# A fused RWKV block and cross-attention kernel: a bias folded into the output bias, spare products removed, loads and the last attention reordered

### What does this kernel compute?

```python
# B=8 sequences, T=112 rows, C=512 columns, 32 heads of 16 in the scan, 16 heads of 32 in the attention
# layer 0, for each sequence
xa = ln(x); sx = shifted(xa) - xa
t = tanh((xa + sx * maa_x) @ maa_w1)                  # then five mixes, xw, xk, xv, xr, xg
w = exp(-exp(time_decay + tanh(xw @ decay_w1) @ decay_w2))
r, k, v, g = xr @ Wr.T, xk @ Wk.T, xv @ Wv.T, silu(xg @ Wg.T)
out = einsum(r, faaaa * k * v + s); s = k * v + w * s # scan over the 112 rows
x = x + (group_norm(out) * gn_w + gn_b) * g @ Wo.T
x = x + sigmoid(xr2 @ fWr.T) * (square(relu(xk2 @ fWk.T)) @ fWv.T)
# layer 1: latents = x; keys and values come from the context (375 rows) and the latents
q = latents @ q_w + q_b
k, v = split(concat(context, latents) @ kv_w + kv_b)
attn_out = softmax(mask(q @ k / 32)) @ v
attn_out = attn_out @ out_w + out_b + latents
out = gelu(rmsnorm(attn_out) @ mlp_w1 + mlp_b1) @ mlp_w2 + mlp_b2 + latents
```

### What was edited?

The 12 and 10 spare products that PE ran in period -1 are gone. `v_b` is no longer added when the attention's output is split: a new `value_bias` multiplies it by `out_w` once, in the period of sequence 7, and `out_bias` adds the row to the output bias. The split is then one copy on ACT and one subtract on DVE where each had four. The loads of Wo, fWk, fWr and fWv are issued earlier or in another order. In the last attention the splits of h1 and w1 stand elsewhere in the programs of DVE and ACT.

```diff
             def first_weights():
                 sp.dma_start(W["Wr"], a["wbig"][:, 2]).then_inc(s["wr_loaded"], 16)
...
+                rows_of = a["wbig"][:, 4].rearrange("(h j k) m n -> j m h k n", j=NT, k=NT)
+                for j in range(NT):
+                    for m in range(NT):
+                        p = j * H + m * HT
+                        sp.dma_start(W["Wo"][p:p + HT, :, :], rows_of[j, m]).then_inc(s["wlate_loaded"], 16)
                 norm_vectors(0, "gn_w")
...
                 if i == 0:
-                    block_weight()
+                    tail_weight(1, "wlate_loaded")
                 if i == 1:
-                    tail_weight(1, "wmix_loaded")
-                    tail_weight(2, "wmix_loaded")
+                    tail_weight(3, "wr_loaded")
...
                 if i == 0:
+                    tail_weight(2, "wlate_loaded")
                     norm_vectors(1, "gn_b")
-                if i == 1:
-                    tail_weight(3, "wr_loaded")
...
+            def out_bias():
+                dve.wait_ge(s["ob_loaded"], 16)
+                dve.wait_ge(s["vbo_ready"], 1)
+                v.tensor_tensor(ob_rows[:, :], bank[2][0:T, :], ob_rows[:, :], ALU.add).then_inc(s["ob_ready"], 1)
...
                 gated(a_)
+                out_bias()
                 residual(a_)
...
             def attention_low(b):
                 dve.wait_ge(s["lt_hi_ready"], b + 1)
-                for k in range(NT):
-                    i = v.scalar_tensor_tensor(out=lt_lo[:, k, :], in0=lt[:, k, :], scalar=V["v_b"][:, k:k + 1],
-                                               in1=lt_hi[:, k, :].bitcast(F32), op0=ALU.add, op1=ALU.subtract)
-                i.then_inc(s["lt_ready"], 1)
+                v.tensor_tensor(lt_lo[:, :, :], lt[:, :, :], lt_hi[:, :, :].bitcast(F32), ALU.subtract
+                                ).then_inc(s["lt_ready"], 1)
...
                 group_max(b, 0, 1)
-                if b == B - 1:
-                    h1_low(1, 0, 2)
-                    h1_low(2, 2, 4)
                 group_max(b, 1)
                 if b:
                     rms_start(b - 1)
                 if real(b + 1):
                     mask(b + 1)
+                else:
+                    h1_low(1, 0, 2)
+                    h1_low(2, 2, 4)
+                    w1_low(0, 0, 0)
                 if b:
                     rms_end(b - 1)
-                if b == B - 1:
-                    w1_low(0, 0, 0)
                 group_max(b, 2)
...
             def attention_high(b):
                 act.wait_ge(s["ao_ready"], b + 1)
-                columns(lt_hi, lt, None, "v_b", "lt_hi_ready")
+                c_.copy(lt_hi[:, :, :], lt[:, :, :]).then_inc(s["lt_hi_ready"], 1)
...
                     h1_high(0, 2)
-                    h1_high(2, 4)
                 exps(b, 1)
                 if more:
                     kv_keep(b + 1, 2 if full else 1)
                 else:
                     kv_keep(b, 7)
+                    act.wait_ge(s["qp_ready"], B)
+                    h1_high(2, 4)
+                    act.wait_ge(s["w1_loaded"], 16)
+                    w1_high(0, 0)
                 keep_turned(b, 1)
                 if full:
                     kv_keep(b + 1, 3)
                 if not more:
-                    act.wait_ge(s["qp_ready"], B)
-                    act.wait_ge(s["w1_loaded"], 16)
-                    w1_high(0, 0)
                     w1_high(1, 1)
...
-            def spare_products(n):
-                for _ in range(n):
-                    t_.matmul(bank[4][:, 0:P], head_mean[:, :], ident[:, :], start=True, stop=True)
...
             def hidden_keys(b):
-                if b == 0:
-                    pe.wait_ge(s["wmix_loaded"], 32)
...
+            def value_bias():
+                pe.wait_ge(s["raw_loaded"], 16 * NT)
+                pe.wait_ge(s["mix_ready"], B * NMIX)
+                for k in range(NT):
+                    i = t_.matmul(bank[2][0:T, :], V["v_b"][:, k:k + 1].broadcast_to([P, T]), W["ow"][:, k, :],
+                                  start=k == 0, stop=k == NT - 1)
+                i.then_inc(s["vbo_ready"], 1)
...
-                if i == -1:
-                    spare_products(12)
...
-                if i == -1:
-                    spare_products(10)
...
                 if i + 1 == B:
+                    value_bias()
                     kv(0, 0)
...
                     pe.wait_ge(s["kv_kept"], (b + 1) * NPC if b < B - 1 else before_last)
+                    pe.wait_ge(s["ob_ready"], 1)
                     wait(pe, "ri_kept", b)
```

More of the change, by code:

```diff
@@ L241, in build @@
             kkp_ready rrp_ready kk_relu kk_ready ffn_ready rrt_ready ffg lat_ready latT_ready latc_ready
-            lat_stored latc_stored st1 mv1 ve1 rstd1 init_pool init_dve wmix_loaded
+            lat_stored latc_stored st1 mv1 ve1 rstd1 init_pool init_dve vbo_ready ob_ready
             wsplit_hi wsplit cx_loaded0 cx_loaded1 cx_hi_ready cx_ready kv_ready kv_kept qp_ready qt_ready
@@ L298, in tail_weight, with first_weights @@
                 sp.dma_start(tail[:, n], a["wbig"][:, 4 + n]).then_inc(s[loaded], 16)
-            def block_weight():
+            def first_weights():
+                sp.dma_start(W["Wr"], a["wbig"][:, 2]).then_inc(s["wr_loaded"], 16)
+                sp.dma_start(staged["Wg"][:, :, :], a["wbig"][:, 3]).then_inc(s["wg_loaded"], 16)
+                sp.dma_start(s0[:], a["s0"]).then_inc(s["s0_loaded"], 16)
+                sp.dma_start(x_t[:, :], a["x"][0]).then_inc(s["xt_loaded"], 16)
                 rows_of = a["wbig"][:, 4].rearrange("(h j k) m n -> j m h k n", j=NT, k=NT)
@@ L305, in block_weight @@
                         sp.dma_start(W["Wo"][p:p + HT, :, :], rows_of[j, m]).then_inc(s["wlate_loaded"], 16)
[L307 to L311, removed]
                 norm_vectors(0, "gn_w")
@@ L564, in latents_and_bias @@
                 pool.wait_ge(s["lat_back"], 16 * (b + 1))
-                pool.wait_ge(s["ob_loaded"], 16)
+                pool.wait_ge(s["ob_ready"], 1)
                 g.tensor_tensor(lat_in[:, :], lat_in[:, :], ob_rows[:, :], ALU.add).then_inc(s["latob_ready"], 1)
@@ L1476, in block_output @@
                 if b == 0:
-                    pe.wait_ge(s["wlate_loaded"], 16 * NT * NT)
+                    pe.wait_ge(s["wlate_loaded"], 16 * (NT * NT + 2))
                 pe.wait_ge(s["yg_ready"], b + 1)
```

### What did one profiled run look like?

The page is one execution under the profiler, slowest core; times in us unless marked ns, Lnnn a source line. Parts: engine busy times, 40 slices in busy tenths (PEclk is TensorE's granted clock), DMA queues, the critical chain, the costliest instruction groups (busy, mean ns, idle before and its releaser), DMA issues.

```text
span 950.2 us, 17750 instructions
## 1 busy us (share of the span) xinstructions
PE 895.5 (94%) x6924; PEld 698.5 (74%) x6924; DVE 562.2 (59%) x1309; ACT 428.6 (45%) x981; POOL 230.7 (24%) x243
## 2 busy tenths in 40 slices
PE   6587999999999989999999999999999989999998
PEld 6566768777777755667878787878777767888886
DVE  3598999999999896342323333333433456445444
ACT  4214242333334444436666666666666773333331
POOL 3545546564546494000000000000000002001000
PEclk9888999999999998999999999999999999999999
DMA  7647656372736532015010101010100240002001
GB/s 259 168 105 201 181 152 155 104 200 79 186 85 176 145 94 67 27 24 232 9 53 8 53 9 52 9 53 8 53 8 10 90 148 1 0 0 69 9 0 39
DMA packets 40602, 78.95 MB, mean 83 GB/s; under 512 B 17805, under 2 KB 23949, under 8 KB 38734
## 3 DMA queue, kind: packets, MB, share of 16 engines
q1 hardware_dynamic: 40526, 77.91, 28.7%
HBM read 68.72 MB, written 9.18 MB: 82 GB/s over the span
## 4 chain that ended last, share of the span: by engine, by line
PE 39%; issue 11%; DVE 2%; ACT 2%; DMA 1%; POOL 1%; DVEq 0%; ACTq 0%; POOLq 0%
PE bank L1718 9%; PE bank L1706 7%; PE bank L1596 6%; PE bank L1590 5%; PE bank L1669 3%; PE bank L1611 3%; PE bank L1661 2%; PE bank L1691 2%; PE bank L1625 1%; ACT smb L1209 1%; DMA lat_in<-lat_scratch 1%; DVE lt_lo L872 1%; PE bank L1679 0%; PE bank L1345 0%; POOL lat_in L566 0%
## 5 line engine op out<-in xcount | busy, mean ns | idle before, releaser
L856 DVE CUSTOM_DVE_ANT_0 smb<-bank,mask 112x487 f32<-112x487 f32 x128 | 78.6, 660 | 102.1 <-issue 102.1
L649 DVE TENSOR_TENSOR_SCAN scan<-bank,scan 128x448 f32<-128x448 f32 x128 | 132.1, 1073 | 8.5 <-POOL scan L506 8.5
L1351 PEld LDWEIGHTS bank<-xj,front 128*128 128x128 f32 x1024 | 119.6, 196 | 14.4 <-issue 8.1
L1351 PE MATMUL bank<-xj,front 128*128 128x112 f32 x1024 | 122.0, 280 | 5.8 <-POOL xj L494 5.8
L503 POOL TENSOR_TENSOR scan<-scan,ks 128x896 f32<-128x896 f32 x64 | 124.1, 1939 | 10.6 <-DMA scan<-v_scratch 10.5
L1209 ACT ACTIVATE smb<-smb,nmax 112x487 f32<-112x487 f32 x128 | 88.4, 692 | 77.4 <-DVE nmax L856 76.8
L480 POOL TENSOR_TENSOR small<-small,neghalf 112x1 f32<-112x1 f32 x24 | 13.4, 560 | 402.0 <-DVE small L882 308.1
L656 DVE TENSOR_TENSOR scan<-scan,bank 128x896 f32<-128x896 f32 x64 | 68.8, 1078 | 0.8
L494 POOL TENSOR_TENSOR xj<-tmp,xa 128x448 f32<-128x448 f32 x40 | 42.4, 1062 | 82.3 <-DVE tmp L618 82.3
L1669 PE MATMUL bank<-ident,smb 112*122 112x112 f32 x512 | 59.8, 262 | 2.7 <-ACT smb L1209 1.3
L1669 PEld LDWEIGHTS bank<-ident,smb 112*122 112x122 f32 x512 | 51.4, 138 | 10.8 <-ACT smb L1209 7.6
(11 more groups left out here) (180 smaller groups left out, 1871.9 us busy)
## 6 DMA issues: line engine op xcount, KB each, us to landing
scan<-v_scratch SPq DMA_DIRECT2D x64, 448.0 KB, 5.8
cx<-in_ctxt SPq DMA_DIRECT2D x8, 750.0 KB, 5.0
raw_w<-in_wbig SPq DMA_DIRECT2D x4, 1024.0 KB, 8.7
w<-in_w SPq DMA_DIRECT2D x1, 4096.0 KB, 12.7
w<-in_w SPq DMA_DIRECT2D x2, 2048.0 KB, 7.9
v_scratch<-vt SPq DMA_DIRECT2D x64, 56.0 KB, 1.8
tail<-in_wbig SPq DMA_DIRECT2D x3, 1024.0 KB, 10.8
front<-in_wbig SPq DMA_DIRECT2D x2, 1024.0 KB, 10.1
```

Of the source, the lines that this page charges most:

```text
L649: n = v.tensor_tensor_scan(flat, decay, flat, 0.0, ALU.mult, ALU.add)
L856: v.tensor_tensor_reduce(sm[r], bank[r][0:T, 0:NKEY], mask_b[b % 2][:, :], -1.0 / DH, 3e38, ALU.add, ALU.min, nmax[:, h:h + 1]).then_inc(s ...
L1351: i = t_.matmul(tiles(dst)[:, m, :], w[:, k, m * P:(m + 1) * P], x[:, k, :], start=k == 0, stop=k == NT - 1)
```

### How long did it take before?

| | before |
|---|---|
| median of 3 runs | 949.87 us |
| profiled execution, its time | 951.9 us |
| its span | 950.2 us |
| PE busy | 895.5 us (94%) |
| DVE busy | 562.2 us (59%) |
| ACT busy | 428.6 us (45%) |
| POOL busy | 230.7 us (24%) |
| mean granted TensorE clock | 0.983 |

### What happened to the run time?

Run time went up by 0.75%.

The changed kernel is slower: 956.6 us (953.47 to 959.64, seven runs) against 949.68 us (947.3 to 951.9, seven runs) on the same chip. The ratio is 1.0075, with a 95% interval from 1.005 to 1.0099. Two more sets of runs, on chips 14 and 11 and beside the kernel before there, gave 1.0089 [1.0062, 1.0116] and 1.0063 [1.0039, 1.0087]. A ratio here is an estimate over all runs of a set and not the quotient of its two medians; the two differ by up to 0.12%, which is within the intervals.

The account below looks back on a forecast made before the run. PE was taken to set the pace after the first sequences, busy for 94% of the span. The terms 0.5 - 1 + 2.8 - 3.1 + 2.5 summed to +1.7 us, giving 951.6 us, range 947.5 to 956.

Parts of the forecast that it names:

- the start: Before the first values: missing spare products hardly matter behind Wg; Wo's 16 issues ahead of the value store cost +0.5 us.
- The folded bias in the attention: Between first and second maximum: one wide subtract (0.63 us) replaces four lt_lo operations (1.07 us), -3.1 us over seven sequences.
- The bias product: Sequence 7's period: four fp32 products over 512 columns, only 0.73 us fitting into the wait for rows_t; net +2.8 us.
- The last attention: h1_low and w1_low between the norm's start and end push back PE's turn of rows_y and ScalarE's copies: +2.5 us.
- The gain from one weight less: Before sequence 1's last chunks: one weight less to load, about -1 us.

### Why was the prediction wrong?

The prediction put the time at 951.6 us, with a range from 947.5 to 956; it was 956.6 us, just outside, against 949.68 us before. What failed is the start. Without its two changes (loads and spare products as before, bias folded, last attention reordered) the prediction's other terms give +2.2 us, and that kernel measured a ratio of 1.0023, 2.2 us. With them, on the same chip, it was 1.0063. So the start, which was put at +0.5 us and -1 us, cost some 3 to 4 us (0.40% by the ratios, 3.0 us by the medians). The terms one by one:

- **The folded bias in the attention: right.** Seven sequences were to gain 0.44 us each, 3.1 us, from one subtract in place of four operations. The subtract took 0.62 us instead of 1.07, and the gain was 0.51 us each, 3.6 us.
- **The bias product: right.** It was put at +2.8 us; the stage with it got 2.4 us longer. With the folded bias as the only change the kernel took 0.9987 of the time of the kernel before, which agrees with the -1.2 us that these two give (2.4 less 3.6); the interval, 0.9967 to 1.0006, also holds 1.
- **The last attention: right in mechanism and nearly in size.** The subtracts and casts of the MLP's operands now run between the start and the end of the norm. The wait of PE before it turns the normalised rows grew from 0.68 to 2.81 us, ScalarE's copies of the turned probabilities moved behind the casts, and in six of seven executions with this order the scores after the pause ran slowly (1.98 us and not 1.09; the granted clock from 764 to 767 us was 0.72 after a stretch of 3 us in which PE was busy for 0.24). Put at +2.5 us, it cost 2.96 in the stretch from the last sequence's second scores to the MLP's first output product. With this order put back alone the stretch was 24.86 us again, as before the change, and the ratio was 1.0011 instead of 1.0063 to 1.0089. Added to the folded bias alone, the order moved the ratio from 0.9987 to 1.0023, 3.4 us.
- **The start: wrong, and this is the step that failed.** It was put at +0.5 us, on the argument that the first values wait for the weight Wg anyway, so that a slower PE hardly matters, and that the load of Wo fills a gap in the traffic. In three profiled executions the first scan came at 41.80, 39.09 and 41.10 us instead of 37.39, so 1.7 to 4.4 us late. Three things were missed. Loads ahead of the store are not free in a gap: the 16 small loads of the norm's scale (gnv), which now stand behind Wo in the queue, were issued until 24.3 to 25.8 us and not 19.1, and the reload followed the first store, issued at 27.1 us, by 5.45 to 8.13 us instead of 5.04. With these small loads moved behind the store it followed by 5.05 us. The megabyte issued behind Wg may also delay Wg, which was there at 22.63, 20.79 and 22.29 us in the three, and at 20.69 to 21.86 in five executions with the old loads. And the slack behind Wg was too small for a slow PE: the 64 products that give the values took 7.37 us in all four executions with the spare products and 8.89 to 10.25 in all seven without. Where Wg was in time (20.79 us), they held the values to 26.51 us, against 25.13 before.
- **The gain from one weight less: wrong.** -1 us was expected from lighter traffic before the last chunks of sequence 1. From the first scan to the third store of values it was 67.15 us before and 66.93 after, 0.2 us; over all traces it was 65.3 to 67.2 us with the old loads and 65.8 to 67.5 with the new ones, leaving out the one with the gnv loads moved.

The main cause of the measured outcome is thus two losses against the fold's gain of 1.2 us: the later start by way of loads and missing spare products, and the reordered last attention. The start is the one that the prediction had as a gain of 0.5 us. With the last attention as before, loads and missing spare products together cost 2.3 us (1.0011 against 0.9987 for the folded bias alone, on one chip); with it as changed 3.8 us (1.0063 against 1.0023, on another). The last attention's stretch took 27.25 to 27.84 us in six executions with the new order, 29.06 in the one with the gnv loads moved, and 24.86 to 25.21 in four with the old one.

How the start's loss divides is not settled. Each part can be compared in three pairs of kernels, all with the folded bias, that differ in this part alone. Most pairs are across chips, and each ratio has an interval of 0.15 to 0.27% to either side:

| part | pairs with at least one other part as before | pair with both others changed |
|---|---|---|
| spare products removed | 0.9987 to 1.0009; 1.0023 to 1.0044 | 1.0011 to 1.0063 ... 1.0089 |
| last attention reordered | 0.9987 to 1.0023; 1.0009 to 1.0044 | 1.0011 to 1.0063 ... 1.0089 |
| loads moved | 1.0009 to 1.0011; 1.0023 to 1.0011 | 1.0044 to 1.0063 ... 1.0089 |

The new loads put the first scan 1.4 to 4.1 us later in every such pair of traces, yet in two of the three pairs the time did not rise; their share in the time is therefore not shown. Removing the spare products cost 0.2% in two pairs, more than the 0.8 us or less by which the first scan moved with the old loads. The undos of single parts from the changed kernel add up to more than the whole. The new loads added to the folded bias alone were not run.

The profiled executions alone understated the loss, 4.2 us against 6.9 in the medians: the one of the kernel before was the slowest of its seven. Of the 6.9 us, -1.2 for the fold, 3.0 for the last attention and 3 to 4 for the start account for 5 to 6; the rest is within the spread of the three sets (5.3 to 6.9 us by the medians).

### What carries over to other kernels?

Work that moves to an idle engine or queue is free only if what comes next on it isn't on the critical path: here the loads put ahead of a store in one queue held up the reload behind it by 0.4 to 3.1 us, though the DMA engines looked half idle, and subtracts put between the two halves of a norm delayed PE, which waits for the norm, by 2.1 us. Before moving something out of an idle stretch, find out whose wait the new place lies in. When an operation waits for two things that come close together, count the second one's slack before calling the first the bound.

### What was not expected of the hardware?

**Loads in pieces of few partitions moved at a third to a half of the rate.** Mean DMA share and GB/s (last two columns) in stretches, first before the change with whole weights under way, then in the changed kernel with Wo's pieces of eight partitions:

```profile
14.00:20.00 6.00, 5.51 (x62) 4.96 (x62) 3.34 (x14) 1.98 (x4) 2.00 (x3) 1.00 1.01 372
```

```profile
24.00:28.00 4.00, 4.00 (x36) 4.00 (x34) 0.00 (x0) 3.05 (x4) 0.00 (x0) 1.00 0.55 123
```

From 22 to 26 us the share was 0.53 to 0.56 in all six executions with Wo there, at 123 to 186 GB/s. The Trainium skill ("DMA: Bandwidth & Descriptors", section "Why a DMA increments its semaphore by 16 and not by 1") says that a DMA issued from SyncE runs on the largest number of engines up to 16 that divides the slowest dimension of both sides, and on the lowest-numbered ones; for a piece of eight partitions that would be eight. The share of 0.55 agrees with it. The pieces also differ from the whole weights in that they are rows of 2 KB and not of 8 KB, and no run separates the two.

**The granted clock makes single stretches of the same program take either of two times.** The output product of sequence 6, in the period of sequence 7, on PE's timeline, in the run with the fold alone:

```profile
354.29 3.69 PE L1363 MATMUL bank<-tail,yg 128*112 128x512 f32 x8 [1.66 <-DVE yg L683]
```

It took 6.74 us in the kernel before and 6.63 in the changed one, after a pause of 1.67 us in both, and 6.5 to 6.7 us, after the same pause, in six of the nine other profiled executions; in three it took 3.69 us. The mean granted clock from 340 to 366 us was 0.87 before and 1.00 in the run with the fold alone: both levels, 1.2 and 2.4 GHz, in one case and only the upper in the other. Three microseconds of a run's time hang on this, as much as the largest part of the change: with the bias folded, it was 65.7 us from this product to the first scores of the attention in the three executions with 3.69 us, and 68.5 to 68.7 in the others. The times of one kernel in one set spread over 3 to 11 us. The Trainium skill ("TensorE: Matmul & The Clock Gate", section "What's actually happening") says that activity releases the clock and that the moment varies from run to run; the two times for one product agree with it.
